# Eight-core graph network kernel: whole graphs of 512 nodes per GNN operation, leaky relu on ScalarE with one exponential, four state products in plain fp32

## The chip, the cores and the metric

The kernel runs on all 8 cores of one Trainium2 chip. Each core computes 2 of the 16 graphs and no core waits for another. The metric is the device time in microseconds of the slowest core; the median of the runs counts. The engines are called PE (TensorE, matrix products), ACT (ScalarE), DVE (VectorE), POOL (GpSimd) and SP (SyncE, which issues most DMAs).

## The reference

Four blocks follow one another on `x` of shape (16, 512, 128), with one adjacency matrix `adj` (512 x 512); each adds its result to its input and normalises the rows.

```python
def step(h, _):                       # block 0, gated GNN, 5 steps, h starts as x
    m = einsum('nm,bmd->bnd', adj, h); av = concatenate([m, m])
    u3 = h @ u3_w.T + u3_b
    z = sigmoid(av @ w3_w.T + w3_b + u3)
    r = sigmoid(av @ w4_w.T + w4_b + u3)
    hv = tanh(av @ w5_w.T + w5_b + (r * h @ u5_w.T + u5_b))
    return (1 - z) * h + z * hv
# block 1, attention: h = x @ W
e = leaky_relu(h @ a_src [rows] + h @ a_dst [columns], 0.2)
attn = softmax(where(adj + eye == 0, -1e9, e), axis=-1);  out = elu(attn @ h)
# block 2: sum over k of (adj^k @ x) @ weight_k, k = 0..3
# block 3: e = outer sum of two projections, normalised over the whole matrix, times adj plus adj
alpha = softmax(leaky_relu(e, 0.2), axis=1);  out = sigmoid(alpha @ x)
x = layernorm(x + block(x))           # after each of the four
```

## The kernel before

Each engine runs a list of stages written out by hand, `(stage, graph, ...)`, in exactly that order; semaphores carry the dependences. The two graphs of a core, 0 and 1, run through the same four blocks with graph 0 ahead, so that one graph's products fill PE while the other waits for ACT and DVE. A stage name in the diff is a small function on one engine.

In the GNN a stage handles one half of a graph: 256 of its 512 nodes (`half(a)`). Node states lie transposed, features on partitions (`hT`), and natural, nodes on partitions. For a step PE forms the messages (`message_high`, `message_low`: natural state times adjacency), ACT copies them rounded to fp32r (`taken_high`, tile `mT_hi`) and DVE forms what the rounding lost (`taken_low`, `mT_lo`). A product of high accuracy is three fp32r products: high times high, low weight times high, high weight times low. `state_part` is the product with `u3`, `r_high` and `r_low` that with `w4`, `candidate_part` with `w5`, `z_sum` with `w34`. `candidate_state` is a product in plain fp32, which PE runs as two passes. ACT then takes tanh three times (`r_tanh`, `z_tanh`, `candidate_tanh`), DVE combines (`reset`, `keep_old`, `update_fresh`, `update`), PE transposes the new state (`to_natural`), and ACT and DVE split it again (`natural_high`, `natural_low`, and `state_high`, `state_low` for the transposed one). So one step of one graph has a chain of ACT, DVE and PE work between its messages and the next step's.

PSUM has 8 banks. Graph g owns four: two `mix` and two `gate` banks. Before the change each bank holds two halves for different uses: messages and candidates in a `mix` bank, gates and transposes in a `gate` bank.

In the attention of block 1 a row tile t (128 rows by 512 columns) goes through `line_scores` (DVE: near projection plus mask, with the row maximum), `row_maximum`, `row_shift`, `row_biases` (DVE, one column each), `line_exps` (ACT: two exponentials, one for each branch of the leaky relu), `probabilities` (DVE: the larger of the two, with its sum), `prob_turn` and `attend` (PE). In block 3 a column tile goes through `scaled_row` (ACT), `edge_scores` and `leaky` (DVE), `edge_exp` (ACT), `share` (DVE) and `gather` (PE). `keep_warm` and `warm_up` are products that nobody reads.

The rows below name lines of helpers: L252, L253 and L256 are the three fp32r products of a high-accuracy product (L256 also `message_low`), L298 and L300 `message_high`, L364 `candidate_state`, L448 `lift` in block 2, L413 `attend`, L262 `warm_up`, L570 every copy of ACT, L620 `r_tanh`, L652 the first exponential of `line_exps`, L703 `edge_exp`, L892 `reset`, L990 `probabilities`, L1059 `edge_scores`, L1085 `share`.

## Time and profile before

| | |
|---|---|
| median of 3 runs | 157.79 us (157.47, 157.79, 175.81) |
| the profiled execution | 157.05 us |
| span of its slowest core (core 6) | 155.3 us |
| spans of the 8 cores | 152.1 to 155.3 us |
| busy: PE, weight loads, DVE, ACT, POOL | 138.4, 132.7, 117.5, 90.1, 13.1 us |

The profile is of one execution, on its slowest core. The span runs from the core's first instruction to its last; the profiled execution's own time is 1.75 us more than it. A busy PE is not a PE at its peak, since matrix products overlap; what counts is how far apart they start.

### The profile page before, as it was taken

To read this page: it belongs to the slowest core of one execution; us is meant where nothing else is said; L and a number is where in the kernel's file an instruction comes from. 1 tells how busy PE (TensorE), PEld (TensorE's weight loads), DVE (VectorE), ACT (ScalarE), POOL (GpSimd) and SP (SyncE) were. 2 spreads that over 40 slices of the span, in tenths; PEclk is the share of its full clock that TensorE was granted. 3 is DMA by queue.
4 is the path that set the end of the run, shared out by engine and by line. 5 is a ranking of instruction groups with operands and counts; after the bars stand their busy time and mean duration, and the time that the engine had idled before them with its cause. 6 is when DMAs were issued, how large, how long until landed. Compare 5 with 4: busy or idle time off the path is not lost.

```text
span 155.3 us, 3159 instructions; the slowest of 8 cores (152.1 to 155.3 us)
## 1 busy us (share of the span) xinstructions
PE 138.4 (89%) x1102; PEld 132.7 (85%) x1102; DVE 117.5 (76%) x452; ACT 90.1 (58%) x219; POOL 13.1 (8%) x23
## 2 busy tenths in 40 slices
PE   0289999999999999999999997899999999979930
PEld 0179999999999999999879894799999999979920
DVE  0256899898788938999999999882944386649993
ACT  3172687455877455782879944697321296448610
POOL 0000000000000000001100014000122200310052
PEclk9999999999999999999999999999999999999997
DMA  3899200000000000000000000000000000000002
GB/s 74 154 330 308 114 4 2 2 0 4 0 0 4 0 0 0 0 6 0 0 0 4 0 0 2 4 0 2 0 4 0 0 0 4 2 0 4 0 34 101
DMA packets 2319, 4.53 MB, mean 29 GB/s; under 512 B 256, under 2 KB 1152, under 8 KB 2176
## 3 DMA queue, kind: packets, MB, share of 16 engines
q1 hardware_dynamic: 2160, 4.13, 9.0%
q10 hardware_dynamic: 144, 0.20, 0.6%
q8 instruction: 9, 0.15, 0.4%
q14 instruction: 6, 0.05, 0.1%
HBM read 3.81 MB, written 0.52 MB: 28 GB/s over the span
## 4 chain that ended last, share of the span: by engine, by line
PE 71%; DVE 15%; DMA 5%; ACT 2%; issue 2%; POOL 1%; POOLq 1%; SPq 0%; DVEq 0%; ACTq 0%
PE bank L448 14%; PE bank L256 12%; PE bank L298 6%; PE bank L300 6%; PE bank L252 6%; PE bank L253 6%; PE bank L437 5%; PE bank L364 5%; DMA adjT<-adj_tr 5%; DVE stats L938 3%; PE bank L373 2%; PE bank L413 2%; PE bank L262 2%; DVE scores L1059 2%; DVE x_all L960 1%
## 5 line engine op out<-in xcount | busy, mean ns | idle before, releaser
L448 PE MATMUL bank<-lifted,adjT 128*128 128x130 f32 x192 | 23.4, 275 | 0.0
L1196 POOL TENSOR_TENSOR rstd<-var_eps,minus_half 128x2 f32<-128x2 f32 x16 | 11.7, 734 | 134.4 <-DVE var_eps L954 118.5
L448 PEld LDWEIGHTS bank<-lifted,adjT 128*128 128x128 f32 x192 | 22.4, 191 | 0.0
L298 PE MATMUL bank<-adjT_hi,hN_hi 128*128 128x256 f32 x78 | 21.9, 306 | 0.3 <-ACT hN_hi L570 0.3
L300 PE MATMUL bank<-adjT_lo,hN_hi 128*128 128x256 f32 x78 | 20.1, 283 | 0.0
L252 PE MATMUL bank<-mT_hi,w_hi 128*128 128x256 f32 x60 | 19.2, 321 | 0.0
L253 PE MATMUL bank<-mT_hi,w_lo 128*128 128x256 f32 x60 | 16.9, 282 | 0.0
L256 PE MATMUL bank<-mT_lo,w_hi 128*128 128x256 f32 x60 | 16.9, 284 | 0.0
L298 PEld LDWEIGHTS bank<-adjT_hi,hN_hi 128*128 128x128 f32 x78 | 15.0, 192 | 0.7 <-ACT hN_hi L570 0.5
L300 PEld LDWEIGHTS bank<-adjT_lo,hN_hi 128*128 128x128 f32 x78 | 14.9, 191 | 0.2
L256 PE MATMUL bank<-adjT_hi,hN_lo 128*128 128x256 f32 x78 | 14.8, 286 | 0.0
L570 ACT ACTIVATE mT_hi<-bank 128x256 fp32r<-128x256 f32 x20 | 7.5, 380 | 11.2 <-PE bank L256 11.1
L620 ACT ACTIVATE work<-bank,bias_r 128x256 f32<-128x256 f32 x20 | 9.2, 472 | 5.6 <-PE bank L256 5.5
L364 PE MATMUL bank<-work,u5h 128*128 128x256 f32 x40 | 12.0, 382 | 0.0
L252 PEld LDWEIGHTS bank<-mT_hi,w_hi 128*128 128x128 f32 x60 | 11.4, 191 | 0.4 <-DVE w_lo L768 0.2
L256 PEld LDWEIGHTS bank<-adjT_hi,hN_lo 128*128 128x128 f32 x78 | 11.7, 191 | 0.1
L253 PEld LDWEIGHTS bank<-mT_hi,w_lo 128*128 128x128 f32 x60 | 11.4, 191 | 0.2
L256 PEld LDWEIGHTS bank<-mT_lo,w_hi 128*128 128x128 f32 x60 | 11.3, 190 | 0.0
L630 ACT ACTIVATE work<-bank,bias_h 128x256 f32<-128x256 f32 x20 | 9.4, 477 | 2.8 <-PE bank L364 2.8
L625 ACT ACTIVATE work<-bank,bias_z 128x256 f32<-128x256 f32 x20 | 9.4, 473 | 1.7 <-PE bank L256 1.5
L892 DVE SCALAR_TENSOR_TENSOR work<-work,hT 128x256 f32<-128x256 f32 x20 | 8.2, 422 | 2.7 <-ACT work L620 2.5
L904 DVE SCALAR_TENSOR_TENSOR work<-work 128x256 f32<-128x256 f32 x20 | 8.4, 422 | 1.9 <-ACT work L625 0.9
(147 smaller groups left out, 331.7 us busy)
## 6 DMA issues: line engine op xcount, KB each, us to landing
adjT<-adj_tr SPq DMA_DIRECT2D x4, 256.0 KB, 8.2
mask<-adj_nat SPq DMA_DIRECT2D x1, 1024.0 KB, 10.8
x_all<-x_nat SPq DMA_DIRECT2D x2, 256.0 KB, 6.7
out<-x_all SPq DMA_DIRECT2D x4, 128.0 KB, 1.9
temp<-temp_pack SPq DMA_DIRECT2D x1, 448.0 KB, 9.1
temp<-temp_pack SPq DMA_DIRECT2D x1, 384.0 KB, 8.9
keep<-keep_pack ACTq DMA_DIRECT2D x1, 194.5 KB, 5.6
late<-late_pack SPq DMA_DIRECT2D x1, 66.0 KB, 8.1
```

What stands on the lines that cost most here:

```text
L252: mm(psum, w_hi, mv_hi, start=start, stop=False, skip_group_check=True)
L253: return mm(psum, w_lo, mv_hi, start=False, stop=False, skip_group_check=True)
L256: return mm(psum, w_hi, mv_lo, start=False, stop=stop, skip_group_check=True)
L298: mm(messages_in(g, a), hN_hi[g][:, j, :], adjT_hi[:, a, j, :], start=(j == 0), stop=False, skip_group_check=True)
L300: mm(messages_in(g, a), hN_hi[g][:, j, :], adjT_lo[:, a, j, :], start=False, stop=False, skip_group_check=True)
L364: mm(candidate_in(g, a), u5h[:, :], rh[g][:, half(a)], start=False, stop=True, skip_group_check=True).then_inc(candidate_ready[g], 1)
L448: last = mm(cheb_rows(g, power, b)[:, t, :], adjT[:, b, j, tile(t)], lifted[g][:, nth, j, :], start=False, stop=(j == NT - 1), skip_group_ ...
L620: nc.scalar.activation(tr[g][:, half(a)], gates_in(g, a), ACT.Tanh, bias=bias_r[:, :], scale=0.5 / 2**step).then_inc(tr_ready[g], 1)
L625: nc.scalar.activation(tz[g][:, half(a)], gates_in(g, a), ACT.Tanh, bias=bias_z[:, :], scale=0.5 / 2**step).then_inc(tz_ready[g], 1)
L630: nc.scalar.activation(th[g][:, half(a)], candidate_in(g, a), ACT.Tanh, bias=bias_h[:, :], scale=1 / 2**step).then_inc(th_ready[g], 1)
L904: stt(fresh[g][:, half(a)], tz[g][:, half(a)], 1.0, th[g][:, half(a)], ALU.add, ALU.mult).then_inc(fresh_ready[g], 1)
L1196: tt(rstd[i][g][:, tiles], var_eps[i][g][:, tiles], minus_half[:, tiles], ALU.pow).then_inc(rstd_ready[g], 1)
```

## The change

- Every GNN stage handles a whole graph of 512 nodes: the argument a goes, `at(step, half)` becomes `after(step)`, and the four banks of a graph hold messages, candidates, gates and transposes, one bank each.
- The first messages of graph 0 are four plain fp32 products (`message_tile`), one for each tile of the adjacency as it lands; the adjacency and x are laid out in DRAM so that each load is one piece.
- Four of the ten `state_part` products, those of (graph, step) in `WHOLE_STATE`, are plain fp32 and need neither `state_high` nor `state_low`.
- `line_exps`, `row_biases` and `probabilities` become `line_leaky` (ACT: Prelu with the row's bias) and `line_exp` (ACT: one exponential that also gives the sum). In block 3 two of the eight `leaky` move from DVE to ACT (`edge_bend`).
- PE runs nine unread products before any data is there, and eight after the first transposes.
- The lists of PE, ACT and DVE are new.

```diff
+BENT_ON_ACT = ((1, 1), (1, 3))
+WHOLE_STATE = ((0, 0), (1, 0), (1, 3), (1, 4))
-        def messages_in(g, a):
-            return mix[g][a][:, 0:H]
+        def messages_in(g):
+            return mix[g][0][:, :]
+            def message_tile(j):
+
+                if j == 0:
+                    pe.wait_ge(x_loaded[0], 16)
+                pe.wait_ge(adjT_loaded[j], 16)
+                last = mm(messages_in(0), x_all[:, 0, j, :], adjT[:, j, :], start=(j == 0), stop=(j == NT - 1),
+                          skip_group_check=True)
...
+            def state_part(g, step):
+                if (g, step) in WHOLE_STATE:
...
+                    mm(gates_in(g), k["u3T"], hT[g][:, :], start=True, stop=False, skip_group_check=True)
                     return
...
-            def taken_high(g, step, a):
-                act.wait_ge(m_ready[g], at(step, a))
-                copy(mT_hi[g][:, half(a)], messages_in(g, a)).then_inc(m_hi_ready[g], 1)
+            def taken_high(g, step):
+                act.wait_ge(m_ready[g], after(step))
+                copy(mT_hi[g][:, :], messages_in(g)).then_inc(m_hi_ready[g], 1)
...
-                nc.scalar.activation(e_hi[g][t % 2], scores[g][:, t, :], ACT.Exp, bias=bias_1[g][:, t:t + 1])
-                nc.scalar.activation(e_lo[g][t % 2], scores[g][:, t, :], ACT.Exp, bias=bias_s[g][:, t:t + 1],
-                                     scale=SLOPE).then_inc(exps_ready[g], 1)
+                nc.scalar.activation(raised[g][:, t], scores[g][:, t, :], ACT.Prelu, bias=gatN[g][:, t, D:D + 1],
+                                     alpha=SLOPE).then_inc(bent_ready[g], 1)
+
+            def line_exp(g, t):
+                act.wait_ge(bent_ready[g], t + 1)
+                act.wait_ge(row_steps[g], 2 * t + 2)
+                nc.scalar.activation(scores[g][:, t, :], raised[g][:, t], ACT.Exp, bias=shift[g][:, t:t + 1],
+                                     accum_out=row_sum[g][:, t:t + 1]).then_inc(probs_ready[g], 1)
...
+            def edge_bend(g, j):
+                act.wait_ge(edge_scores_ready[g], j + 1)
+                nc.scalar.activation(edge[g][:, j, :], edge[g][:, j, :], ACT.Prelu, alpha=SLOPE).then_inc(
+                    edge_bent[g], 1)
...
-            def row_biases(g, t):
-            def probabilities(g, t):
-                stt(scores[g][:, t, :], e_hi[g][t % 2], 1.0, e_lo[g][t % 2], ALU.mult, ALU.max,
-                    accum_out=row_sum[g][:, t:t + 1]).then_inc(probs_ready[g], 1)
...
-                    (start_turn, 0, 0), (start_turn, 0, 1), (message_high, 0, 0, 0, 0), (warm_up,),
+                    (warm_up, 9), (start_turn, 0), (warm_up, 8),
+                    (message_tile, 0), (message_tile, 1), (state_part, 0, 0),
```

Three places of the order are shown, each before and then after. The first is PE at the end of step 3 of graph 1, from its last gate products to graph 0's projections (bank2, bank3, bank6 and bank7 are graph 1's). Before:

```order
L252 MATMUL bank7<-mT_hi_1,w34_hi 128x256
L253 MATMUL bank7<-mT_hi_1,w34_lo 128x256
L256 MATMUL bank7<-mT_lo_1,w34_hi 128x256
L252 MATMUL bank3<-mT_hi_1,w5_hi 128x256
L253 MATMUL bank3<-mT_hi_1,w5_lo 128x256
L256 MATMUL bank3<-mT_lo_1,w5_hi 128x256
L380 MATMUL bank0<-keep,x_all 128x128 x2
L380 MATMUL bank1<-keep,x_all 128x128 x2
L364 MATMUL bank3<-work_1,u5h 128x256
L387 MATMUL bank1<-work_0,w_dst 128x512
L397 MATMUL bank4<-w_ext,work_0 128x130 x2
```

After:

```order
L267 MATMUL bank2<-adjT_hi,hN_lo_1 128x512 x4
L382 MATMUL bank5<-keep,hT_0 128x128 x4
L331 MATMUL bank6<-hT_1,keep 128x512
L263 MATMUL bank6<-mT_hi_1,w4_hi 128x512
L264 MATMUL bank6<-mT_hi_1,w4_lo 128x512
L267 MATMUL bank6<-mT_lo_1,w4_hi 128x512
L263 MATMUL bank3<-mT_hi_1,w5_hi 128x512
L264 MATMUL bank3<-mT_hi_1,w5_lo 128x512
L267 MATMUL bank3<-mT_lo_1,w5_hi 128x512
L263 MATMUL bank6<-mT_hi_1,w34_hi 128x512
L264 MATMUL bank6<-mT_hi_1,w34_lo 128x512
L267 MATMUL bank6<-mT_lo_1,w34_hi 128x512
```

Before, the two halves alternate, and one half's products stand between the other half's product and its next use. After, every product appears once at double width, the state product (L331) is one plain fp32 product, and graph 0's transposes (L382) are the only work of the other graph between graph 1's messages and the end of its gates.

The second place is ACT where graph 0's attention runs beside graph 1's step 4. Before:

```order
L652 ACTIVATE raised_0<-scores_0,bias_1_0 128x512
L653 ACTIVATE raised_0<-scores_0,bias_s_0 128x512
L570 ACTIVATE mT_hi_1<-bank2 128x256
L652 ACTIVATE raised_0<-scores_0,bias_1_0 128x512
L653 ACTIVATE raised_0<-scores_0,bias_s_0 128x512
L570 ACTIVATE mT_hi_1<-bank3 128x256
L620 ACTIVATE work_1<-bank6,bias_r 128x256
```

After:

```order
L615 ACTIVATE raised_0<-scores_0,gatN_0 128x512
L621 ACTIVATE scores_0,row_sum_0<-raised_0,shift_0 128x512
L615 ACTIVATE raised_0<-scores_0,gatN_0 128x512
L539 ACTIVATE mT_hi_1<-bank2 128x512
L621 ACTIVATE scores_0,row_sum_0<-raised_0,shift_0 128x512
L615 ACTIVATE raised_0<-scores_0,gatN_0 128x512
L584 ACTIVATE work_1<-bank6,bias_r 128x512
```

A row tile still takes two ACT instructions, now a Prelu and an exponential that depends on it, and graph 1's single copy (mT_hi_1) has moved behind the third of them.

The third place is DVE in the last column softmax, that of graph 1. Before:

```order
L1059 ISA scores_1,col_max_1<-raised_1,adjT 128x512
L1059 ISA col_max_1 128x1
L1065 TENSOR_SCALAR col_neg_1<-col_max_1 128x1
L1074 SCALAR_TENSOR_TENSOR scores_1<-scores_1 128x512
L1069 SCALAR_TENSOR_TENSOR col_shift_1<-col_max_1,col_neg_1 128x1
L1065 TENSOR_SCALAR col_neg_1<-col_max_1 128x1
L1059 ISA scores_1,col_max_1<-raised_1,adjT 128x512
L1059 ISA col_max_1 128x1
L1074 SCALAR_TENSOR_TENSOR scores_1<-scores_1 128x512
```

After:

```order
L998 ISA scores_1,col_max_1<-raised_1,adjT 128x512
L998 ISA col_max_1 128x1
L1003 TENSOR_SCALAR col_neg_1<-col_max_1 128x1
L1012 SCALAR_TENSOR_TENSOR scores_1<-scores_1 128x512
L1007 SCALAR_TENSOR_TENSOR col_shift_1<-col_max_1,col_neg_1 128x1
L1003 TENSOR_SCALAR col_neg_1<-col_max_1 128x1
L1007 SCALAR_TENSOR_TENSOR col_shift_1<-col_max_1,col_neg_1 128x1
L998 ISA scores_1,col_max_1<-raised_1,adjT 128x512
L998 ISA col_max_1 128x1
L998 ISA scores_1,col_max_1<-raised_1,adjT 128x512
```

After, the leaky relu (L1012) of the second column tile is gone from DVE, and the scores of the third and fourth follow each other directly.

## Rows read from the trace of the kernel before

**Rows 1.** The page, busy time of each engine over the span.

```profile
PE 138.4 (89%) x1102; PEld 132.7 (85%) x1102; DVE 117.5 (76%) x452; ACT 90.1 (58%) x219; POOL 13.1 (8%) x23
```

**Rows 2.** Busy time by stage: us, engines (instructions), clock, DMA share, GB/s.

```profile
0.00:14.10 14.10, 6.83 (x30) 6.13 (x31) 5.03 (x16) 5.47 (x11) 0.30 (x5) 1.00 0.79 215
14.10:25.20 11.10, 11.10 (x92) 10.86 (x92) 9.87 (x30) 7.35 (x22) 0.00 (x0) 1.00 0.22 72
25.20:65.40 40.20, 40.20 (x321) 39.55 (x320) 33.38 (x104) 25.67 (x69) 0.00 (x0) 1.00 0.00 1
65.40:78.50 13.10, 12.91 (x98) 11.91 (x97) 12.23 (x42) 8.74 (x22) 1.45 (x2) 1.00 0.01 2
78.50:98.00 19.50, 17.68 (x131) 15.17 (x130) 18.77 (x86) 14.13 (x32) 2.75 (x4) 1.00 0.01 1
98.00:134.00 36.00, 35.97 (x320) 35.78 (x321) 22.67 (x104) 20.08 (x45) 4.08 (x6) 1.00 0.01 2
134.00:155.30 21.30, 13.73 (x120) 13.26 (x118) 15.60 (x76) 8.66 (x20) 4.56 (x7) 0.95 0.07 26
```

**Rows 3.** The chain that ended last, by time: start us, us, what.

```profile
43.45 0.43 PE bank L364 x2
...
64.99 0.48 PE bank L256 x4
...
107.64 2.68 PE bank L413 x24
110.32 1.79 PE bank L448 x16
```

**Rows 4.** Groups of ACT instructions by form: busy us, mean ns | idle before.

```profile
L620 ACT ACTIVATE work<-bank,bias_r 128x256 f32<-128x256 f32 x20 | 9.2, 472 | 5.6 <-PE bank L256 5.5
L570 ACT ACTIVATE mT_hi<-bank 128x256 fp32r<-128x256 f32 x20 | 7.5, 380 | 11.2 <-PE bank L256 11.1
L652 ACT ACTIVATE raised<-scores,bias 128x512 f32<-128x512 f32 x8 | 5.7, 717 | 0.4 <-DVE bias_s L985 0.4
L570 ACT ACTIVATE work<-bank 128x512 f32<-128x512 f32 x8 | 4.5, 592 | 1.7 <-PE bank L407 1.7
L703 ACT ACTIVATION_READ_ACCUMULATOR scores<-scores,col_shift 128x1 f32 x8 | 1.5, 188 | 0.0
```

**Rows 5.** Groups of DVE instructions by form, the same columns.

```profile
L892 DVE SCALAR_TENSOR_TENSOR work<-work,hT 128x256 f32<-128x256 f32 x20 | 8.2, 422 | 2.7 <-ACT work L620 2.5
L990 DVE SCALAR_TENSOR_TENSOR scores<-raised 128x512 f32<-128x512 f32 x8 | 5.5, 682 | 0.7 <-ACT raised L653 0.7
```

**Rows 6.** Instructions in order of time, the start: start us, us, engine, what.

```profile
6.44 1.09 PE L318 MATMUL bank<-keep,x_all 128*128 128x128 f32 x4 [6.44 <-DMA keep<-keep_pack]
...
10.20 3.16 PE L262 MATMUL bank<-mean_of 128*128 128x128 f32 x14
...
13.67 0.40 PE L256 MATMUL bank<-adjT_hi,hN_lo 128*128 128x256 f32 x2
13.91 0.28 PE L252 MATMUL bank<-hT_hi,u_hi 128*128 128x256 f32 x1
...
14.11 0.38 ACT L570 ACTIVATE mT_hi<-bank 128x256 fp32r<-128x256 f32 x1 [1.74 <-PE bank L256]
...
14.53 0.42 DVE L768 TENSOR_TENSOR mT_lo<-bank,mT_hi 128x256 fp32r<-128x256 f32 x1 [1.09 <-ACT mT_hi L570]
...
16.07 0.38 PE L252 MATMUL bank<-mT_hi,w_hi 128*128 128x256 f32 x1
```

**Rows 7.** Instructions in order of time, the last column softmax, DVE.

```profile
139.51 0.69 DVE L1059 CUSTOM_DVE_ANT_1 scores<-raised,adjT 128x512 f32<-128x512 f32 x1 [0.91 <-ACT raised L697]
...
140.86 0.68 DVE L1074 SCALAR_TENSOR_TENSOR scores<-scores 128x512 f32<-128x512 f32 x1
141.46 0.15 DVE L1069 SCALAR_TENSOR_TENSOR col_shift<-col_max,col_neg 128x1 f32<-128x1 f32 x1
...
146.73 0.25 DVE L1085 TENSOR_SCALAR raised<-x3N,col_inv 128x128 f32<-128x128 f32 x1
```

More of the change, by code:

```diff
@@ L29, in at, with after, splits @@
     return 2 * step + half + 1
+def after(step):
+    return step + 1
+BENT_ON_ACT = ((1, 1), (1, 3))
+WHOLE_STATE = ((0, 0), (1, 0), (1, 3), (1, 4))
+def splits(g, step):
+    return sum((g, i) not in WHOLE_STATE for i in range(step + 1))
 def build(nc, x_nat, adj_nat, adj_tr, keep_pack, late_pack, temp_pack, w_gat, out):
-    _, G, NT, D = x_nat.shape
+    G, _, NT, D = x_nat.shape
     N = NT * P
@@ L351, in z_sum @@
[L351 to L361 removed]
+            def message_tile(j):
[4 more added lines that the diff above has]
+                          skip_group_check=True)
+                if j == NT - 1:
+                    last.then_inc(m_ready[0], 1)
@@ new lines, in message_high @@
+            def message_high(g, step, part):
+                pe.wait_ge(hN_hi_ready[g], after(step) - (1 - g))
+                for j in range(part * HT, (part + 1) * HT):
+                    if not step:
+                        pe.wait_ge(adj_lo_ready, j + 1)
+                    mm(messages_in(g), hN_hi[g][:, j, :], adjT_hi[:, j, :], start=(j == 0), stop=False,
+                       skip_group_check=True)
+                    mm(messages_in(g), hN_hi[g][:, j, :], adjT_lo[:, j, :], start=False, stop=False,
+                       skip_group_check=True)
@@ new lines, in message_low, with start_turn @@
+            def message_low(g, step):
+                pe.wait_ge(hN_lo_ready[g], after(step) - (1 - g))
+                for j in range(NT):
+                    last = low_mm(messages_in(g), hN_lo[g][:, j, :], adjT_hi[:, j, :], j == NT - 1)
+                last.then_inc(m_ready[g], 1)
+            def start_turn(g):
+                pe.wait_ge(x_loaded[g], 16)
+                pe.wait_ge(keep_loaded, 16)
+                for t in range(NT):
+                    last = nc.tensor.transpose(turned_in(g)[:, tile(t)], x_all[:, g, t, :], ident)
+                last.then_inc(x_turned[g], 1)
@@ L1151, in _ @@
[L1151 to L1154 removed]
+                    (constants,), (u3_parts,), (biases,), (u5_half,), (adj_low, 0), (adj_low, 1), (adj_low, 2),
```

662 lines of the change are left out of this document (264 added, 398 removed).

## The prediction, made blind

> **What bounds the kernel now.** I read the busy times first [rows 1], then the stages [rows 2], then the chain that ended last [rows 3]. PE is busy 89% of the span, DVE 76%, ACT 58%, but no one engine bounds all of it. The stages show four regimes. From 14.1 to 65.4 us PE is never idle (51.3 of 51.3 us): the GNN of both graphs is bound by how fast products follow each other. From 78.5 to 98.0 DVE is busy 18.8 of 19.5 us and PE has holes: graph 1's last GNN step, graph 0's attention and the row normalisations queue on DVE. From 98 to 134 PE is full again with block 2 and graph 1's attention. From 134 to the end the chain is a single file of small steps of DVE, POOL and ACT. So an instruction that is removed from ACT or DVE before 65 us is worth nothing by itself, and one removed from PE there is worth its time.
>
> **Prices of a product.** Products overlap, so the price is the distance between starts. Four fp32r products of 256 columns take 0.48 us, 0.119 each; two fp32 passes of 256 columns take 0.43, so 0.215 each; 24 fp32 passes of 128 columns take 2.68 and 16 of 130 columns 1.79, 0.112 each for both widths [rows 3]. That 128 and 130 columns cost the same shows a floor under narrow products that isn't the streaming of columns. An fp32r product of 512 columns isn't in the trace. It streams as long as an fp32 pass of 256 columns, so its lower bound is 0.215; its upper bound is twice 0.119, 0.238. I take 0.22: the fp32 pass, plus most of the 0.007 that fp32r costs above fp32 at equal streaming (0.119 against 0.112). A plain fp32 product of 512 columns is two passes of twice 0.215, so 0.86.
>
> The page "TensorE: Matmul & The Clock Gate" of the Trainium skill, section "Back-to-back issue gap", counts 512 columns as 518 cycles, an estimate of 0.216 us for such a product; with that price the time would come out 0.9 us lower than mine (216 products by 0.004). No row here shows one.
>
> **Prices on ACT and DVE.** A copy from PSUM takes 380 ns for 256 columns and 592 for 512 [rows 4], so 212 ns for 256 more; tanh goes from 472 to about 684. DVE goes from 422 to 682 [rows 5]. So a whole-graph operation costs 0.21 to 0.26 us more than a half in a chain, though less than two halves. ACT starts 0.20 us after the last product, which is when the next one starts (13.91 to 14.11) and DVE 0.04 after ACT ends (14.49 to 14.53) [rows 6].
>
> **The start (0 to 25.2 us): -1.0.** Before, graph 0's first messages are fp32r products that wait for rounded copies of the adjacency, and the first w4 product runs at 16.07 [rows 6]. After: data at 6.44 as before, four transposes to 7.3, sixteen unread passes of 0.21 (fourteen took 3.16, at half the 0.112 rate, the 1.2 GHz level) to 10.7, eight message passes of 0.43 and the fp32 state product of 0.86 to 15.0, then 0.20 + 0.59 for the copy: 15.8. By then the full 2.4 GHz must be granted, as it was from 13.2 on before; if PE stays at 1.2 for the ten passes, 4.3 us are lost, but sixteen passes run ahead of them, and the row shows the rise after about as much work. From 15.8 PE has r 0.66, graph 1's messages 12 x 0.22 = 2.64, z, candidate 1.32, candidate_state 0.86, the folding 0.56, graph 1's fp32 state 0.86, r and candidate 1.32, in sum 8.2, and 0.2 of waiting for graph 1's rounded input: 24.2. The same work was done at 25.2 before.
>
> **The middle (25.2 to 65.4): -1.0.** This stretch holds 270 fp32r products, 32.1 us, and 8 us of transposes and candidate_state that keep their price. After, 135 x 0.22 = 29.7: PE needs 2.4 us less. Against it stand waits. The chain of one graph from its last message product to its next first one, with whole graphs: 0.20 + copy 0.59 + rest 0.04 + 0.68, r_low 0.06 + 0.22, tanh 0.20 + 0.68, reset 0.04 + 0.68, product 0.06 + 0.86, tanh 0.20 + 0.68, two updates 0.08 + 1.36, transposes 0.06 + 0.44, copy 0.20 + 0.59, 0.06: 8.0 us; the same sum with half-graph prices is 5.8. The cover is the other graph's products of a step, 21 x 0.22 + 0.66 + 0.86 + 0.44 = 6.6, and this graph's own products off the chain (state, r_high, candidate, z), 2.4: 9.0. So the chain is covered with 1.0 to spare where the list alternates and no copy queues. I followed the new lists by hand with these prices. Three places wait: graph 1's messages of step 2 for natural_high, which ACT runs behind z_tanh and candidate_tanh of graph 0 (0.95), and two of 0.3 and 0.15 in step 3. Sum 1.4; -2.4 + 1.4 = -1.0. The work saved on ACT and DVE (two fixed parts become one, state_high and state_low gone for four of ten) is hidden.
>
> **Graph 1 loses its partner (65.4 to 78.5): +1.0.** At the first place of the order graph 0 is through its GNN; between graph 1's messages and its new state only four transposes stand beside its own products. The chain is bare. By hand, from graph 0's last messages to graph 1's state of step 3: 14.2 us against 13.1 now [rows 2]. Halves hid part of it, since one half's products ran while the other's tanh did. DVE's row normalisations of graph 0 also stand ahead of graph 1's reset and keep_old.
>
> **Attention of graph 0 (78.5 to 98.0): -0.3.** DVE loses four probabilities (about 0.74 each with the read of their sum), four row_biases (0.14), state_low (0.67) and six fixed parts (0.07): 4.6 us of its 18.8. If DVE were the bound that would be the gain. But graph 1's step 4 is now one chain of whole-graph operations, 11.1 us by hand to its new state, as now, and then the same row normalisations with their waits for POOL, 8.1. On ACT each row tile costs two instructions of 0.72 as before, and the read of a sum, 0.19, more [rows 4]. Sum 19.2 against 19.5.
>
> The page "ScalarE: Activation LUTs" of the Trainium skill, section "Rules for kernel authors", says to run relu and max on VectorE and not on ScalarE; the rival "ACT takes over" below is what that would mean here.
>
> **Block 2 (98 to 134): 0.** The same products in nearly the same order. Graph 1's four row tiles take ACT about 1.4 each; 5.8 us of x2_turn, weigh and lift cover them. If they don't, it costs up to 0.5.
>
> **The end (134 on): -0.3.** From graph 1's first edge_scores (139.51) to its last share (146.98) is 7.5 us now [rows 7]. DVE loses two leaky relus of 0.60 (140.86 to 141.46); ACT gains two of about 0.6 to 0.72 that stand ahead of exponentials. By hand the last share comes after 7.4, and the last gather 0.3 earlier. Bounds -1.2 (both leaky relus were the path) and +0.6 (ACT is).
>
> **Sum.** -1.0 - 1.0 + 1.0 - 0.3 + 0 - 0.3 = -1.6. The profiled execution of 157.05 becomes 155.4; the median of 157.79, 0.74 above it, becomes **156.2**. About 2% is what a measurement of this kernel can tell from no change: 154.6 to 160.9.
>
> **Rivals.**
> - *The relief pays.* Graph 1's last chain isn't what ends 78.5 to 98, DVE is; then up to 3 of the 4.6 us come off, and with a product at 0.215 and few waits: 156.2 - 3.2 = 153.0. For it: DVE at 96% there [rows 2]. Against: the removed work isn't on graph 1's chain.
> - *Whole-graph chains stay bare* (slower). The chain is 2.2 us longer per step of a graph and PE waits for it. In eight steps after the first, 1.0 us of margin is used up by queueing and the rest is bare: 1.2 x 5, and 2.2 in steps 3 and 4 of graph 1 less the 1.0 I have: in all +5 on my sum, 161.2. It decides from 4 us of PE idle between 25 and 65. Against it: the lists alternate strictly.
> - *A wide product costs two narrow ones*, 0.238: PE saves nothing, 135 x 0.018 = +2.4, half of it hidden by waits that vanish: 157.4.
> - *ACT takes over* attention and the column softmax: four reads of sums and two leaky relus, +1.0: 157.2. For it: ACT is already busy 14.1 of 19.5 us there, with 18.8 of DVE that it feeds [rows 2]. Against: the merged copies and state_high give ACT back more than the reads cost.
> - That Prelu brings table loads: the order shows one load in both kernels, so no chance.
>
> **Chances.** Forecast 0.45, relief 0.31, bare chains 0.08, two narrow 0.09, ACT 0.07. Faster by over 2%: 0.32 (relief and the low edge of mine), slower 0.07, within 0.61. The range takes in relief and, above, the product at 0.238 with 1 us of further waits: 152.8 to 158.6; it leaves out the bare chains.
>
> **What would show it.** Starts of L306 to L308 0.22 us apart; PE's idle between the second step and graph 0's last messages near 1.4 us; graph 0's last message product at 63 to 64 us; from there 14 us to graph 1's state of step 3; 19 us more to the first product of block 2; 36 us of full PE; the last softmax 7.4 us. I am wrong if PE idles 3 us or more in the middle, if the stretch after graph 1's step 3 shrinks below 17.5, or if the clock rises after the first messages.

## The result, and the profile after

The changed kernel took 158.71 us (median of 20 runs, 157.13 to 159.57 but for one disturbed run) against 157.46 for the kernel before on the same chips: ratio 1.0061, 95% interval 1.0037 to 1.0085. It is about 1 us slower where I forecast 1.6 us faster, and the median lies just outside my range of 152.8 to 158.6. The profiled execution took 158.97 us, its slowest core 157.1.

First the cores of that execution: span, and mean granted clock.

```profile
core 0: 155.2 us, clock 0.989
core 1: 154.7 us, clock 0.989
core 2: 157.1 us, clock 0.967
core 3: 153.4 us, clock 1.000
core 4: 154.8 us, clock 0.978
core 5: 154.3 us, clock 0.989
core 6: 154.8 us, clock 0.989
core 7: 156.3 us, clock 0.989
```

The same program on graphs of the same size spreads over 3.7 us, and span goes with clock: 153.4 at 1.000, 157.1 at 0.967. Core 7 is late for its start besides (its w4 product came at 15.36 us, core 6's at 13.07). The time is that of the slowest core. On that core, in 40 slices of the span, PE's busy tenths and its granted clock:

```profile
PE   7999999999989999999899959999999999499991
PEclk9999999999999999999999996899999999957999
```

Twice a slice with PE at 5 or 4 tenths is followed by two slices whose mean clock is 5 to 8 tenths. The kernel before had 9 in every slice of that row but the last. The first place closer up, on a core where the clock fell (core 6) and then on one where it didn't (core 3); columns as in [rows 2], the number behind POOL is the clock (ahead of its first rise this column reads 1.00 too, also where 18 passes took 4.21 us; there the clock is read from the spacing of the passes):

```profile
92.00:94.00 2.00, 0.48 (x3) 0.25 (x3) 2.00 (x9) 0.80 (x2) 0.63 (x1) 1.00 0.00 0
94.00:96.00 2.00, 2.00 (x11) 1.78 (x12) 1.72 (x9) 0.77 (x2) 1.30 (x2) 0.64 0.00 0
96.00:98.00 2.00, 2.00 (x5) 0.86 (x5) 0.69 (x3) 0.39 (x1) 0.07 (x1) 0.51 0.00 0
```

```profile
92.00:94.00 2.00, 0.46 (x3) 0.20 (x2) 1.97 (x10) 0.57 (x2) 0.89 (x2) 1.00 0.00 0
94.00:96.00 2.00, 1.66 (x11) 1.44 (x12) 1.93 (x10) 1.06 (x4) 1.04 (x2) 1.00 0.00 0
96.00:98.00 2.00, 1.87 (x10) 0.96 (x9) 1.60 (x8) 1.21 (x4) 0.34 (x1) 1.00 0.00 0
```

Both cores have the hole: PE is busy 0.48 and 0.46 of 2 us. One falls to 1.2 GHz behind it, the other doesn't. Of the eight cores, 0, 1, 2, 4 and 6 fell here, and 2, 4, 5 and 7 at the second place. The kernel before had 0.94 of 2 us at its emptiest here (core 3) and fell on no core. PE's instructions of core 6 at both holes (start us, us; in brackets the idle time before it and who ended it):

```profile
93.11 0.44 PE L388 MATMUL bank<-keep,x_all 128*128 128x128 f32 x2 [1.35 <-DVE x_all L911]
93.96 0.44 PE L388 MATMUL bank<-keep,x_all 128*128 128x128 f32 x2 [0.41 <-DVE x_all L911]
...
95.96 1.92 PE L395 MATMUL bank<-work,w_dst 128*128 128x512 f32 x2
...
136.38 0.39 PE L463 MATMUL bank<-pq_cols,mean_of 128*128 128x8 f32 x2 [2.10 <-DVE pq_cols L962]
```

The first hole is at x1_turn(1,0): graph 0's attention is through earlier than before, and graph 1's rows aren't normalised yet. (On core 3 PE's last attend ended at 92.02 us against 92.40, and the turn began at 93.37 against 92.66.) near_row (L395) pays for it, 1.92 us where two passes of 512 columns take 1.02 at the full clock. The second hole is before pair_means(1). The change moved the pair steps ahead of graph 0's gathers, which had stood between the last lift and pair_means(1), with 0.32 us of idle; now it is 2.10.

The stages of core 6 after, the answer to [rows 2]. The borders are the same events of the program but for the first, which is the first w4 product here (13.07) and lay 2 us ahead of it before (16.07):

```profile
0.00:13.10 13.10, 11.58 (x53) 8.67 (x53) 5.06 (x17) 5.04 (x9) 0.30 (x5) 1.00 0.84 222
13.10:22.00 8.90, 8.90 (x41) 6.73 (x41) 6.99 (x17) 4.72 (x10) 0.00 (x0) 1.00 0.29 101
22.00:62.40 40.40, 39.63 (x170) 29.20 (x168) 31.17 (x64) 21.12 (x34) 0.00 (x0) 1.00 0.00 1
62.40:77.20 14.80, 13.77 (x54) 8.25 (x52) 10.65 (x28) 6.38 (x11) 1.39 (x2) 1.00 0.00 0
77.20:98.80 21.60, 19.43 (x109) 14.89 (x108) 16.47 (x63) 14.29 (x32) 2.77 (x4) 0.92 0.00 1
98.80:134.30 35.50, 35.48 (x316) 35.28 (x316) 18.72 (x84) 19.03 (x47) 3.31 (x5) 1.00 0.01 2
134.30:152.80 18.50, 14.42 (x120) 13.61 (x120) 14.71 (x77) 9.90 (x24) 4.93 (x7) 1.00 0.07 23
```

The start of the same core:

```profile
1.05 4.21 PE L273 MATMUL bank<-mean_of 128*128 128x128 f32 x18 [1.05 <-DVE mean_of L731]
5.39 0.82 PE L322 MATMUL bank<-keep,x_all 128*128 128x128 f32 x4
6.04 1.95 PE L273 MATMUL bank<-mean_of 128*128 128x128 f32 x16
7.83 1.88 PE L296 MATMUL bank<-adjT,x_all 128*128 128x512 f32 x4
...
13.07 0.47 PE L263 MATMUL bank<-mT_hi,w_hi 128*128 128x512 f32 x1 [0.34 <-ACT mT_hi L539]
```

With the unread passes from 1.05 us on, PE has the full clock by 6.04: sixteen passes take 1.95 us, 0.122 each, where I had put 0.21. Before, fourteen took 3.16 [rows 6]. The w4 product comes at 13.07, against 16.07. Of these 3.0 us 1.05 can't be put down to the change: on this core the transposes began at 5.39 and not at 6.44, and in the mean of the cores they began no sooner than before (5.53 against 5.34).

The distance of fp32r products of 512 columns, from message_high(1,3) of that core:

```profile
67.20 0.40 PE L308 MATMUL bank<-adjT_lo,hN_hi 128*128 128x512 f32 x1
67.43 0.39 PE L306 MATMUL bank<-adjT_hi,hN_hi 128*128 128x512 f32 x1
...
68.80 1.07 PE L267 MATMUL bank<-adjT_hi,hN_lo 128*128 128x512 f32 x4
```

From 67.20 to 68.80 there are seven steps, 1.60 us, 0.2286 each. The fixed parts of ACT came as worked out, 592 and 684 (mean ns of one, core 2):

```profile
L539 ACT ACTIVATE mT_hi<-bank 128x512 fp32r<-128x512 f32 x10 | 6.0, 598 | 16.2 <-PE bank L267 13.2
L584 ACT ACTIVATE work<-bank,bias_r 128x512 f32<-128x512 f32 x10 | 6.9, 688 | 7.1 <-PE bank L267 7.0
```

### The profile page after: what moved, and what is told of

It is laid out like the page before. It is cut to its first block, busy times and chain, and to the rows that moved or that the text cites. A ratio compares the mean times of both kernels' runs of the same rounds, so it can differ in the third digit from the quotient of the medians.

```text
span 157.1 us, 2429 instructions; the slowest of 8 cores (153.4 to 157.1 us)
## 1 busy us (share of the span) xinstructions
PE 146.2 (93%) x856; PEld 120.2 (77%) x856; DVE 103.8 (66%) x345; ACT 80.6 (51%) x164; POOL 12.7 (8%) x23
## 4 chain that ended last, share of the span: by engine, by line
PE 82%; DVE 9%; ACT 4%; issue 2%; POOLq 1%; POOL 0%; DVEq 0%
PE bank L456 13%; PE bank L267 10%; PE bank L485 6%; PE bank L373 6%; PE bank L306 6%; PE bank L308 5%; PE bank L263 5%; PE bank L445 5%; PE bank L264 4%; PE bank L273 4%; DVE stats L889 2%; PE bank L421 2%; PE bank L382 2%; PE bank L296 2%; PE bank L395 2%; ACT work L594 2%
## 5 line engine op out<-in xcount | busy, mean ns | idle before, releaser
L306 PE MATMUL bank<-adjT_hi,hN_hi 128*128 128x512 f32 x36 | 15.9, 441 | 0.7 <-ACT hN_hi L539 0.7
L263 PE MATMUL bank<-mT_hi,w_hi 128*128 128x512 f32 x30 | 14.6, 486 | 0.6 <-ACT mT_hi L539 0.3
L539 ACT ACTIVATE mT_hi<-bank 128x512 fp32r<-128x512 f32 x10 | 6.0, 598 | 16.2 <-PE bank L267 13.2
L308 PE MATMUL bank<-adjT_lo,hN_hi 128*128 128x512 f32 x36 | 14.1, 392 | 0.0
L267 PE MATMUL bank<-mT_lo,w_hi 128*128 128x512 f32 x30 | 12.2, 405 | 0.0
L264 PE MATMUL bank<-mT_hi,w_lo 128*128 128x512 f32 x30 | 11.8, 393 | 0.0
L373 PE MATMUL bank<-work,u5h 128*128 128x512 f32 x20 | 10.5, 605 | 0.1
L847 DVE SCALAR_TENSOR_TENSOR work<-work,hT 128x512 f32<-128x512 f32 x10 | 6.9, 687 | 5.4 <-ACT work L584 5.4
L485 PE MATMUL bank<-raised,scores 128*128 128x128 f32 x64 | 10.0, 330 | 0.0
L485 PEld LDWEIGHTS bank<-raised,scores 128*128 128x128 f32 x64 | 9.8, 246 | 0.0
L267 PE MATMUL bank<-adjT_hi,hN_lo 128*128 128x512 f32 x36 | 9.5, 390 | 0.0
L852 DVE SCALAR_TENSOR_TENSOR work<-work,hT 128x512 f32<-128x512 f32 x10 | 6.9, 690 | 3.5 <-ACT work L589 3.3
```

Source lines behind the costliest of these rows:

```text
L263: mm(psum, w_hi, mv_hi, start=start, stop=False, skip_group_check=True)
L264: return mm(psum, w_lo, mv_hi, start=False, stop=False, skip_group_check=True)
L267: return mm(psum, w_hi, mv_lo, start=False, stop=stop, skip_group_check=True)
L306: mm(messages_in(g), hN_hi[g][:, j, :], adjT_hi[:, j, :], start=(j == 0), stop=False, skip_group_check=True)
L308: mm(messages_in(g), hN_hi[g][:, j, :], adjT_lo[:, j, :], start=False, stop=False, skip_group_check=True)
L373: mm(candidate_in(g), u5h[:, :], rh[g], start=False, stop=True, skip_group_check=True).then_inc(candidate_ready[g], 1)
```

## The same program cut at eight events

To compare kernels without the luck of one core, I took eight events from the profiled execution of each run and averaged over its eight cores. Each number but the first and the last is the length of a stretch in us; A, B and E are starts, the others ends. The events: A first w4 product; B first x1_residual of graph 0 (its last state is turned); C graph 1's state of step 3; D its final state; E first product of block 2; F last lift; G last share; H last normalise.

```
kernel                        to A    A-B    B-C    C-D    D-E    E-F    F-G    G-H  |   H
before                       14.84  55.04   7.45  11.01   8.73  35.69  13.01   5.99 | 151.76
changed                      13.40  57.32   6.82  11.28   9.71  35.53  12.71   5.96 | 152.72
changed, three holes filled  13.02  57.30   6.83  11.30   8.83  35.52  12.64   5.46 | 150.90
  and old attention          12.74  57.28   6.82  12.50   9.83  36.24  12.65   5.46 | 153.51
  and late states split      12.66  57.30   6.83  11.95   8.84  35.52  12.64   5.47 | 151.20
  and natural_high first     13.09  58.36   6.83  11.29   8.84  35.52  12.64   5.47 | 152.02
changed, gathers first       13.54  57.28   6.82  11.30   9.65  35.58  12.65   6.37 | 153.18
before, new attention        14.98  55.03   7.45  11.43   9.02  35.68  13.02   5.99 | 152.60
before, start holes filled   14.38  55.13   7.45  11.01   8.73  35.68  13.02   5.98 | 151.39
```

Stretches that an edit doesn't touch agree within 0.1 us from run to run, so a difference of 0.3 in one is a finding. What varies is the start, with the loads, and wherever the clock falls. In the lower rows the word "and" means: on top of the three holes filled.

## The experiments

**Filling the holes.** Unread products (128 columns, fp32, two passes of 0.112 at the full clock) where PE had nothing else:

```diff
-                    (x1_turn, 1, 0), (x1_turn, 1, 1), (project, 1, 0),
+                    (fill, 1, 6), (x1_turn, 1, 0), (fill, 1, 1), (x1_turn, 1, 1), (project, 1, 0),
...
-                    (pair_means, 1), (pair_row, 1), (pair_sums, 1), (gather, 0, 0),
+                    (keep_warm, 1, 2, 8), (pair_means, 1), (pair_row, 1), (pair_sums, 1), (gather, 0, 0),
```

fill(1, n) writes n products into the bank of gates_in(1), which nobody reads any more there. Both edits:

> The changed kernel, with unread products put into its two holes of PE: seven around the turns of graph 1's x1 (91.8 to 94.0 us) and eight before pair_means(1) (134.3 to 136.4). Theory 'the clock': these holes let the granted clock fall to 0.5 on five and on four of eight cores, a core without a fall ends at 153.4 us, one with two at 157.1, and the time is that of the slowest core. Then no core falls before its last gather, the slowest core ends at 155 or sooner and the time is near 156.5, 0.985 to 0.992 of the changed kernel's. Rival 'the chains': the time is lost to longer chains of whole graphs, the clock only goes with it; then the time stays at 158.7, 1.006 of the kernel before, though the clock is at 1.0. A third, 'too short or too late': the falls stay at the same places.

The first edit alone, and the second alone:

> The changed kernel with the seven unread products around the turns of graph 1's x1 alone. 'The clock': falls at 94 to 96 us vanish, those at 137 to 143 stay and get no rarer (each core had them or not on its own); half of the gain of filling both, so some 157.6. 'The chains': 158.7.

> The changed kernel with the eight unread products before pair_means(1) alone. 'The clock': falls at 137 to 143 vanish, those at 94 to 98 stay on some five cores of eight; some 157.6. 'The chains': 158.7.

Measured: both 0.9978 (0.9944 to 1.0012), the first alone 1.0038 (1.0010 to 1.0067), the second alone 1.0007 (0.9987 to 1.0027), against 1.0061 unfilled (medians 157.47, 158.06, 157.54 and 158.71). The first alone can't be told from no gain; the second alone and both together can. In the profiled executions no core fell before its last gather with both, and with one the falls at the other place stayed (six cores and five). That carries "the clock" against "the chains". But the gain of both, 0.8%, is the low end of the 0.8 to 1.5% expected, and the time wasn't near 156.5. Eleven of the twelve runs fell into two groups, 155.75 to 156.07 and 157.26 to 157.85, and in each run of the second one core or more was some 2 us behind the others. In the profiled one it is core 3:

```profile
1.05 4.21 PE L273 MATMUL bank<-mean_of 128*128 128x128 f32 x18 [1.05 <-DVE mean_of L736]
6.26 1.09 PE L327 MATMUL bank<-keep,x_all 128*128 128x128 f32 x4 [0.99 <-DMA keep<-keep_pack]
7.14 3.09 PE L273 MATMUL bank<-mean_of 128*128 128x128 f32 x16
```

A third hole: PE's unread products ended at 5.26, its data came at 6.26. The transposes took 1.09 us and not 0.82 or 0.63, and the sixteen passes 3.09 and not 1.95: half clock. Core 5 of the same execution had the same hole (data at 6.36) and kept the clock, 0.63 and 1.95.

**The third hole.**

```diff
-                    (warm_up, 9), (start_turn, 0), (warm_up, 8),
+                    (warm_up, 13), (start_turn, 0), (warm_up, 4),
```

> The changed kernel with both later holes filled, and with 13 unread products ahead of graph 0's first turn and 4 behind it, where it had 9 and 8. In the runs with both later holes filled the times fall in two groups, near 155.9 and near 157.6; in the second a core gets its full clock only at 9.5 to 10.2 us, where the nine products had ended at 5.2 and x landed at 6.3. If that 1 us hole at the start is the cause, no core is late, all runs lie near 155.9, and the ratio to the kernel before is about 0.991. If the late cores are late for their loads alone, the two groups stay, 0.998.

Measured: 155.63 us (155.56 to 156.33), ratio 0.9911 (0.9880 to 0.9942). The second group is gone, and the cores lie within 1 us:

```profile
core 0: 153.8 us, clock 1.000
...
core 4: 152.8 us, clock 1.000
```

PE of core 3 at the two later holes, now filled up to 0.2 us of idle at the turns and 0.32 ahead of pair_means(1):

```profile
91.92 1.50 PE L284 MATMUL bank<-mean_of 128*128 128x128 f32 x12
93.44 0.44 PE L393 MATMUL bank<-keep,x_all 128*128 128x128 f32 x2
...
132.97 1.95 PE L279 MATMUL bank<-mean_of 128*128 128x128 f32 x16
135.24 0.39 PE L468 MATMUL bank<-pq_cols,mean_of 128*128 128x8 f32 x2 [0.32 <-DVE pq_cols L967]
```

This kernel does the same work as the changed one and is 1.5% faster; its median is the lowest of all.

**Real work in the second hole.** PE's order of the end as before: gather(0,0) and (0,1) ahead of pair_means(1), and all 24 unread products ahead of gather(1,0), where the change has 10 there and 14 behind the last gather.

```diff
-                    (pair_means, 1), (pair_row, 1), (pair_sums, 1), (gather, 0, 0), (gather, 0, 2), (gather, 0, 1),
-                    (gather, 0, 3), (keep_warm, 1, 0, 10), (gather, 1, 0), (gather, 1, 1), (gather, 1, 2),
-                    (gather, 1, 3), (keep_warm, 1, 1, 14)):
+                    (gather, 0, 0), (gather, 0, 1), (pair_means, 1), (pair_sums, 1), (pair_row, 1), (gather, 0, 2),
+                    (gather, 0, 3), (keep_warm, 1, 0, 10), (keep_warm, 1, 1, 14), (gather, 1, 0), (gather, 1, 1),
+                    (gather, 1, 2), (gather, 1, 3)):
```

> The changed kernel with PE's order of the end as in the kernel before: gather(0,0) and gather(0,1) ahead of pair_means(1), pair_sums ahead of pair_row, both groups of unread products ahead of gather(1,0). 'The clock': real work fills the second hole, falls at 137 to 143 vanish, those at 94 stay; some 157.6, as with unread products there. 'The chains': gathers ahead of pair_means(1) delay graph 1's pair steps by up to 0.5 us, 158.7 to 159.2.

Measured 158.64 us, 1.0076 (1.0054 to 1.0099). The falls at 137 us vanished, as expected, but nothing was gained: G-H grew from 5.46 without falls to 6.37. Core 3:

```profile
139.29 5.52 PE L279 MATMUL bank<-mean_of 128*128 128x128 f32 x48
144.65 3.74 PE L485 MATMUL bank<-raised,scores 128*128 128x128 f32 x32
```

48 unread passes run until 144.65 and gather(1,0) stands behind them in PE's queue; with ten products it began at 142.83 (three holes, core 3, which was 0.5 us ahead at pair_means(1)). Nor did c_one come later for the gathers ahead: F-G is 12.65. So a filler costs once it is longer than its hole, and here lies an unpriced gain of the change: G-H is 0.53 shorter without falls (5.99 to 5.46, against the kernel before with its 24 products ahead of gather(1,0)).

**The start.** Without the first nine unread products:

```diff
-                    (warm_up, 9), (start_turn, 0), (warm_up, 8),
+                    (start_turn, 0), (warm_up, 8),
```

> The changed kernel without its first nine unread products. My forecast of the start went by passes at half clock to 10.7 us and put the first w4 product at 15.8; it ran at 13.1. 'Early clock': that gain is the products from 1.05 us on, which bring the full clock at 4 to 7 us; without them w4 runs at 15 to 15.8 and the time is 160.5 to 161.3, ratio 1.02. 'Loads and order': the gain is that the first messages wait for no rounded adjacency; then w4 runs at 13.1 to 13.6 and the time is 158.7 to 159.2.

Measured 158.31 to 161.80 us in seven runs, median 160.78; the ratio, 1.0103 (1.0058 to 1.0147), rests on the three shortest, so the size is poorly known. Neither theory's figure fits all cores: w4 began at 13.16 to 13.42 on the three whose data came by 4.1 us, and at 14.66 to 15.88 on the other five, 14.44 in the mean against 13.40. So the early products are worth 1 us in the mean core. The last core (7):

```profile
7.71 3.09 PE L273 MATMUL bank<-mean_of 128*128 128x128 f32 x16
...
15.88 0.47 PE L263 MATMUL bank<-mT_hi,w_hi 128*128 128x512 f32 x1 [0.34 <-ACT mT_hi L539]
```

This run shows something else. In its profiled execution every core has the first hole as before (1.35 us of idle at x1_turn(1,0), on core 2 PE busy 0.44 of the 2 us from 92 on), and no core fell there; four fell at the second. So the same hole sent five cores down in one execution and none in another.

The same nine added to the kernel before, ahead of its first turn:

```diff
-                    (start_turn, 0, 0), (start_turn, 0, 1), (message_high, 0, 0, 0, 0), (warm_up,),
+                    (warm_up, 9), (start_turn, 0, 0), (start_turn, 0, 1), (message_high, 0, 0, 0, 0), (warm_up, 7),
```

> The kernel before with nine unread products added ahead of its first turn, at 1.05 us. 'Early clock': its later fourteen passes take 1.6 us and not 3.2, and its w4 product comes 1 to 1.6 us sooner than 16.07: 156.2, ratio 0.991. 'Loads and order': its first messages wait for the rounded adjacency anyway, 157.3.

Measured 157.79 us, 1.0017 (0.9990 to 1.0045), no gain; w4 came at 15.21 in the mean core, where it was 14.84. Core 1 from 7 us on:

```profile
7.00:9.00 2.00, 0.38 (x1) 0.39 (x2) 1.03 (x2) 0.79 (x3) 0.00 (x0) 0.94 0.98 329
9.00:11.00 2.00, 2.00 (x8) 1.66 (x7) 1.38 (x2) 1.84 (x6) 0.00 (x0) 0.50 0.97 350
```

Here the full clock came early and went again in the hole before the first messages (2.41 us of idle, for the adjacency), and so on three of the eight cores; on two others it came only at 10 and 14 us. The kernel before with that hole filled too:

```diff
-                    (start_turn, 0, 0), (start_turn, 0, 1), (message_high, 0, 0, 0, 0), (warm_up,),
+                    (warm_up, 13), (start_turn, 0, 0), (start_turn, 0, 1), (warm_up, 4), (message_high, 0, 0, 0, 0),
+                    (warm_up, 12),
```

> The kernel before with 13 unread products at 1.05 us, 4 behind the first turn and 12 in place of 7 behind its first messages, so that PE has no long hole from 1 to 13 us. With nine alone three of eight cores fell back to half clock at 8.6 to 9.0 us, after the hole of 6.5 to 10. If the clock is what the start lacks in both kernels alike, the kernel before gains too: 155.9 to 156.5, ratio 0.990 to 0.994, and the change as such is worth little. If its start waits for loads and rounded copies: 157.4, and the start's 3 us of the change come from its plain fp32 messages.

Measured 156.14 us, 0.9928 (0.9902 to 0.9953). That is the fair opponent: with the clock kept up in both until the last gathers, the kernel before stands at 0.9928 and the changed one at 0.9911 (0.9880 to 0.9942). The change as such is worth about 0.2%, in the mean core 0.5 us (151.39 to 150.90), which the times can't tell from nothing.

**The attention alone.** The kernel before with Prelu and one exponential per row tile, and without probabilities and row_biases:

```diff
-                nc.scalar.activation(e_hi[g][t % 2], scores[g][:, t, :], ACT.Exp, bias=bias_1[g][:, t:t + 1])
-                nc.scalar.activation(e_lo[g][t % 2], scores[g][:, t, :], ACT.Exp, bias=bias_s[g][:, t:t + 1],
-                                     scale=SLOPE).then_inc(exps_ready[g], 1)
+                nc.scalar.activation(raised[g][:, t], scores[g][:, t, :], ACT.Prelu, bias=gatN[g][:, t, D:D + 1],
+                                     alpha=SLOPE).then_inc(bent_ready[g], 1)
...
+                nc.scalar.activation(scores[g][:, t, :], raised[g][:, t], ACT.Exp, bias=shift[g][:, t:t + 1],
+                                     accum_out=row_sum[g][:, t:t + 1]).then_inc(probs_ready[g], 1)
```

> The kernel before with only the attention of the change (leaky relu and one exponential with its sum on ACT, no probabilities and no biases on DVE; ACT's order as before, the two instructions of a tile next to each other; the column softmax as before). DVE loses 3.5 us of its 18.8 between 78.5 and 98. Forecast's view (graph 1's chain and the normalisations end that stretch, not DVE's load): 0 to -0.5 us, 156.8 to 157.3. Rival 'the relief pays': -2 to -3 us, 154.8. Rival 'ACT takes over': +0.5 to +1, 158.

Measured 1.0062 (1.0037 to 1.0088), 1 us slower. C-D is 0.42 longer and D-E 0.29, all else the same. DVE loses 3.5 us of work there and the stretch grows; the pair on ACT, now with the read of the sum, delays graph 1's copies and tanhs that stand behind it. (Core 1: ACT starts graph 1's second copy at 83.76, right behind the read of row tile 1's sum, and DVE has waited 1.24 us for it; before, DVE didn't wait for it.) The reverse, in the changed kernel with its three holes filled; ACT's and DVE's orders around graph 0's attention become

```diff
-                    (projection, 0, 0), (projection, 0, 1), (line_leaky, 0, 0), (line_exp, 0, 0), (line_leaky, 0, 1),
-                    (taken_high, 1, 4), (line_exp, 0, 1), (line_leaky, 0, 2), (r_tanh, 1, 4), (prob_cols, 0, 0),
+                    (projection, 0, 0), (projection, 0, 1), (line_exps, 0, 0), (line_exps, 0, 1),
+                    (taken_high, 1, 4), (line_exps, 0, 2), (r_tanh, 1, 4), (prob_cols, 0, 0),
...
-                    (row_shift, 0, 2), (row_maximum, 0, 3), (row_shift, 0, 3), (taken_low, 1, 4), (reset, 1, 4),
+                    (row_biases, 0, 2), (probabilities, 0, 0), (taken_low, 1, 4), (line_scores, 0, 3), (probabilities, 0, 1),
```

> The changed kernel with its three holes filled, and the attention of the kernel before put back (two exponentials on ACT, their maximum with its sum and the two biases on DVE; the column softmax as changed). The new attention alone made the kernel before 0.6% slower. 'ACT takes over': here too it costs 0.5 to 1.0 us, and without it the time is 154.7 to 155.1, ratio 0.985 to 0.988. 'The relief is needed': the whole-graph chain of graph 1 and the longer operations of DVE make its 3.5 us count here; then 156.2 or more, ratio 0.995.

Measured 158.5 us, 1.0078 (1.0051 to 1.0105), against 0.9911 with the new attention: 2.6 us slower by the ratios, 2.9 by the medians. "The relief is needed" had 156.2 or more. The profile is of the same kernel run once more:

> The same kernel as e10_old_attention once more, for a profile: the one taken there was disturbed. The old attention in the changed kernel cost 2.6 us against the three filled holes alone. If the place is DVE between graph 1's state of step 3 (77 us) and the first product of block 2, that stretch is 2 to 3 us longer than in the run with the three holes filled and DVE is busy in more than 95% of it, with the probabilities between graph 1's own steps. If the place is block 2 or the end, it is there that PE waits, and the stretch is the same within 0.5.

158.44 us, 1.0063 (1.0040 to 1.0086). C-D is 1.20 longer, D-E 1.00, E-F 0.72. The stretch from C to just before E, new attention (three holes, core 3), then old (core 0):

```profile
77.50:96.70 19.20, 18.82 (x119) 15.18 (x119) 15.28 (x59) 13.72 (x29) 2.77 (x4) 1.00 0.01 1
```

```profile
77.50:98.90 21.40, 19.13 (x119) 15.09 (x119) 18.58 (x76) 13.26 (x25) 2.76 (x4) 1.00 0.00 1
```

DVE has 3.3 us more to do, and 2.2 of them count. It is busy only 87%, where I had expected more than 95%. Where the time goes in C-D is seen on PE. Its list wasn't touched, and there prob_turn(0,0) stands ahead of all of graph 1's gate products (in the kernel before, half of them come first). It now waits for row tile 0's probability, 0.83 to 0.87 us on every core. DVE and PE of core 0, then the same turn with the new attention (core 3; both cores had reached C at 77.5):

```profile
82.01 0.68 DVE L941 SCALAR_TENSOR_TENSOR scores<-raised 128x512 f32<-128x512 f32 x1
...
82.76 0.66 PE L421 MATMUL bank<-keep,scores 128*128 128x128 f32 x4 [0.83 <-DVE scores L941]
```

```profile
81.73 0.60 PE L420 MATMUL bank<-keep,scores 128*128 128x128 f32 x4
```

The turn comes 1.03 us later, and graph 1's first w4 product behind it 1.08, nearly all of the 1.20. In D-E row tile 3's probability (0.68 us and its read) stands between graph 1's two x1_residuals on DVE, and PE waits 1.12 us for it. So how much the old attention must cost here isn't shown: I placed its operations and left PE's list alone, and both are in the 2.6 us.

The page "ScalarE: Activation LUTs" of the Trainium skill, section "Rules for kernel authors", sends relu and max to VectorE. The kernel before agrees, at 0.6%. The changed one speaks against it, at 2.6 us, with the order as reservation. In the kernel before the chain stands in ACT's queue; whether in the changed one it stands in DVE's, or only in the order of the lists, is open.

**The late states.** The state products of graph 1's steps 3 and 4 as three products of split operands again:

```diff
-WHOLE_STATE = ((0, 0), (1, 0), (1, 3), (1, 4))
+WHOLE_STATE = ((0, 0), (1, 0))
```

(state_high, 1, 3) and (state_high, 1, 4) come back into ACT's list, each behind natural_high(1,3) and (1,4), and (state_low, 1, 3) and (state_low, 1, 4) into DVE's.

> The changed kernel with its three holes filled, and the state products of graph 1's steps 3 and 4 as three fp32r products of split operands again: PE 0.69 in place of 0.86 each, ACT 0.6 and DVE 0.69 more each. My forecast put the four plain fp32 products at nothing saved and nothing lost: 155.4 to 155.9, ratio 0.990 to 0.992. Rival 'DVE is full there': each rest of 0.69 us goes into graph 1's chain or ahead of the row normalisations, 156.3 to 157, ratio 0.996 to 1.0.

Measured 156.18 us, 0.9937 (0.9914 to 0.9960), 0.4 to 0.5 us above plain fp32; the two intervals overlap. C-D is 0.65 longer, and nothing behind the start moved otherwise. My 0 for them was wrong by about that much.

**The longest wait of the middle.** PE at 45.34 (changed kernel, core 6) waits for natural_high(1,2), which ACT runs behind a tanh:

```profile
44.69 0.60 ACT L539 ACTIVATE hN_hi<-bank 128x512 fp32r<-128x512 f32 x1
...
45.34 0.49 PE L306 MATMUL bank<-adjT_hi,hN_hi 128*128 128x512 f32 x1 [0.69 <-ACT hN_hi L539]
```

The copy moved ahead of candidate_tanh(0,2):

```diff
-                    (z_tanh, 0, 2), (candidate_tanh, 0, 2), (natural_high, 1, 2), (state_high, 1, 2),
+                    (z_tanh, 0, 2), (natural_high, 1, 2), (candidate_tanh, 0, 2), (state_high, 1, 2),
```

> The changed kernel with its three holes filled, and on ACT the copy natural_high(1,2) ahead of candidate_tanh(0,2). PE's longest wait of the middle, 0.85 us at 44.4, is for this copy. If the wait is the order's, 0.4 to 0.7 us come off: 155.1, ratio 0.988. If graph 0's chain is as late as graph 1's, the tanh that now comes 0.6 later gives it back two products on: 155.6, ratio 0.991.

Measured 156.78 us, 0.9967 (0.9948 to 0.9987): 1.1 us slower than without the move, worse than either theory had it. A-B grew by 1.06. PE's idle time in A-B grew from 0.86 to 1.69 us. The tanh belongs to graph 0's chain, and I take it that what waits for it isn't one product but all of graph 0's next step.

## Why the prediction was wrong, step by step

- *Start, forecast -1.0.* w4 came 3.0 us sooner on core 6, 1.4 in the mean of the cores. The mis-sized term is the sixteen passes: 0.21 each was taken from fourteen passes of before [rows 6], at half clock; the changed kernel keeps PE busy from 1.05 us, and they took 0.122, 1.4 us less in all. The rest on core 6 is its earlier data, 1.05, and transposes at nearly the full clock. My risk of "4.3 us lost if PE stays at 1.2" had the right object and looked for it in the wrong place.
- *A product of 512 columns, forecast 0.22.* It is 0.2286, about the middle of my bounds, 0.215 to 0.238. The estimate of 0.216 by the page "TensorE: Matmul & The Clock Gate" of the Trainium skill (section "Back-to-back issue gap") is further off than mine; the measurement decides. At that price 135 products save 1.2 us and not 2.4.
- *Middle, forecast -1.0.* 40.4 us against 40.2, +0.2. The waits were right in place, less in size: PE idle 0.77 us where I had 1.4, the longest at 45 us for natural_high(1,2) (0.69, forecast 0.95). Price and waits together would give -0.5, so the price alone isn't the whole miss. I also had the stretch divided wrongly: 32.1 us of fp32r products and 8 us that keep their price. By the distance from start to start on core 6, the 273 fp32r products took 35.4 us (0.129 each in the mean and not 0.119: the first behind products of another kind takes longer, 0.21 from 25.24 to 25.45), and 24 passes of candidate_state and 20 transposes 4.7. After, the 135 took 33.7 without idle, candidate_state 3.6 and the transposes 2.3 without idle: 1.6 saved, 1.15 lost, 0.8 idle, +0.3 from the first to the last of them. The time of this part came out nearer to the rival "a wide product costs two narrow ones" than to mine, though the price, 0.2286, isn't its 0.238.
- *Graph 1 loses its partner, forecast +1.0.* 14.8 us against 13.1, +1.7. The direction held. The place is graph 0's last step, which I had not worked out apart: from its last messages to x1_residual 7.9 us against 5.7 (core 6); from there to graph 1's state 0.6 less. These 2.2 us are the difference of my own two chain sums, 8.0 and 5.8: graph 0's last chain was bare, and I had put only graph 1's so. No run tests this part by itself.
- *Attention, forecast -0.3.* +0.4 from C to E where the clock doesn't fall, +1.3 with the falls of the changed kernel. The view that DVE's relief is hidden was half right: in the kernel before it is, and ACT's extra work costs 0.7 from C to E and 1.0 in time (rival "ACT takes over", with its mechanism and about its price); in the whole-graph kernel the relief is worth at most 2.6, part of it the order.
- *Block 2, forecast 0.* -0.16.
- *The end, forecast -0.3.* F-G is 0.37 shorter, right in size. Not seen: G-H, 0.53 shorter; with all 24 unread products ahead of gather(1,0) it was 0.91 longer than that, so their place is the likely cause.
- *The step that decided the sign was missing.* I costed PE's new order at the end at nothing and spoke of the clock for the start alone. "Name the work that hides it" I had not done for pair_means(1): the gathers that hid that wait were moved away, a hole of 0.32 us became one of 2.10. Nor did I ask what happens to PE's spread idle of 92 to 98 us when graph 0's attention ends earlier: 1.6 us of idle became 2.0 (core 3), 1.5 of it in one stretch of 2 us. A core that falls in one place loses 1.4 us there: D-E is 0.88 longer in the mean of eight cores, of which five fell. With eight cores, each one holding or falling by itself, and the slowest counting, some core nearly always pays.
- *A rival's sum.* "Whole-graph chains stay bare" was priced at +5, but its own terms, 1.2 x 5 + 2.2 - 1.0, give 7.2. It didn't come true in the middle either way: PE idled 0.77 us there.

With its three holes filled the mean core ends 0.86 us sooner than before (151.76 to 150.90); the sum of my terms, -1.6, has the right sign with parts that err both ways, +2.3 in A-B against -1.8 at the start. That the time, 155.63, then lies 0.6 us from my 156.2 is luck: it takes fillers that the forecast didn't have, and the errors cancel.

The page "TensorE: Matmul & The Clock Gate" of the Trainium skill, section "What's actually happening", says of the granted clock that "the default state is throttled, and activity releases the throttle". Core 6 agrees in both directions: busy from 1.05 us, PE had its full clock by 6 us, and after 0.48 of 2 us busy it lost it. Core 3 lost nothing after 0.46.

## What to carry to other kernels

When an edit makes an engine's waits vanish or moves work out of a wait, look at what PE's idle becomes: nearly the same idle in one piece can cost the clock, and with many cores the slowest pays it. Look at span and clock core by core before any engine's totals; a spread over identical cores that goes with the clock points at a hole, and unread products no longer than the hole close it (here 1.5% of the time). Compare two versions only when both keep the clock; else the comparison is one of their holes.

## What the hardware showed that I had not expected

- Two cores with the same hole (0.48 and 0.46 of 2 us busy) differ: one fell to 1.2 GHz, one kept 2.4. Nor does one execution settle it: with the same hole five cores fell in one kernel's profile and none in another's. A single core's trace doesn't show whether a hole is safe.
- With unread products from 1.05 us on the full clock came at 4.2 to 7.0 us on seven cores of the changed kernel and at 9.5 on the eighth, against 9.0 to 13.2 in the kernel before. After 1 us of idle behind them it was late, at some 10 us, on single cores, which then ended some 2 us behind the others.
- A fall at the second hole lasted longer on some cores than on others; core 2 stayed at half clock past 143 us, its gathers at half speed: 11 passes in 2 us, where core 3 at the full clock shows 20.

```profile
139.00:141.00 2.00, 2.00 (x11) 2.00 (x11) 0.67 (x2) 1.25 (x2) 0.39 (x1) 0.50 0.00 0
```

- Doubling the width of an fp32r product from 256 to 512 columns raised its price from 0.119 to 0.229 us, by 4% less than twice.

What stays open: how much of the 2.6 us of the old attention is the order of DVE and PE, what graph 0's bare last chain costs by a run of its own, why one core falls and another with the same hole doesn't, and whether any of the 0.2% between the two kernels with their clocks kept up is real.
